# A graph transformer layer on one core: edges sorted after the norms, keys fed from the projections, one maximum per pair of heads

**Profile.** One profiled execution on the slowest core, in us unless ns is written; L12 is line 12 of the kernel. 1 busy time (PEld: TensorE's weight loads), 2 busy tenths in 40 slices (PEclk: granted clock), 3 DMA queues, 4 the chain that ended last, 5 costly groups with the idle time before them and its releaser, 6 DMA issues. The chain is left out here.

```text
span 1660.2 us, 25112 instructions
## 1 busy us (share of the span) xinstructions
PE 1386.4 (84%) x8834; PEld 1301.0 (78%) x8834; DVE 806.6 (49%) x1494; ACT 629.0 (38%) x1280; POOL 585.4 (35%) x402
## 2 busy tenths in 40 slices
PE   4799985898548886798888549899999999999994
PEld 4699984787536665797777449799999999999994
DVE  7670005666349994323665335523224455555551
ACT  2211115566239873113665412321113444444440
POOL 2147775566250000501111000011610566666653
PEclk9799995787669997898989769999999999999997
DMA  5254233112410002001224352110222777778764
GB/s 168 92 200 143 48 88 87 32 37 71 190 33 0 1 1 103 9 0 47 74 70 104 83 164 59 65 59 20 69 81 108 242 239 241 238 237 237 236 169 76
DMA packets 58866, 175.27 MB, mean 106 GB/s; under 512 B 27701, under 2 KB 34539, under 8 KB 49578
## 3 DMA queue, kind: packets, MB, share of 16 engines
q1 hardware_dynamic: 44231, 135.54, 24.8%
q0 software_dynamic: 14560, 38.69, 10.2%
HBM read 128.44 MB, written 45.57 MB: 105 GB/s over the span
## 5 line engine op out<-in xcount | busy, mean ns | idle before, releaser
L103 PE MATMUL bank<-room 128*128 128x256 f32 (+2 forms) x1092 | 316.4, 290 | 33.0 <-DVE mix_lo L1726 27.6
L104 PE MATMUL bank<-att_lo,room 128*128 128x256 f32 (+1 forms) x972 | 274.3, 282 | 0.0
L103 PEld LDWEIGHTS bank<-room 128*128 128x128 f32 (+1 forms) x1092 | 207.8, 190 | 34.1 <-DVE mix_lo L1726 28.3
L117 POOL DMA_INDIRECT edges<-set_pair,set_row x160 | 202.5, 1266 | 57.5 <-issue 45.5
L104 PEld LDWEIGHTS bank<-att_lo,room 128*128 128x128 f32 x972 | 185.0, 190 | 0.0
L1973 POOL TENSOR_TENSOR lo_d<-raw_d,room 128x2304 fp32r<-128x2304 f32 x19 | 109.8, 5781 | 164.5 <-ACT room L2124 164.5
L105 PE MATMUL bank<-room,lo_g 128*128 128x256 f32 (+1 forms) x486 | 137.6, 283 | 0.0
L105 PE MATMUL bank<-room,lo_u 128*128 128x256 f32 (+1 forms) x486 | 136.6, 281 | 0.0
L103 PE MATMUL bank<-room,unit_h_hi 128*128 128x384 f32 (+1 forms) x324 | 115.6, 357 | 13.2 <-POOL lo_d L1973 8.1
L104 PE MATMUL bank<-lo_d,unit_h_hi 128*128 128x384 f32 (+1 forms) x324 | 110.9, 342 | 0.0
L105 PE MATMUL bank<-room,unit_h_lo 128*128 128x384 f32 (+1 forms) x324 | 110.9, 342 | 0.0
(11 more groups left out here) (315 smaller groups left out, 3676.1 us busy)
## 6 DMA issues: line engine op xcount, KB each, us to landing
raw_d<-in_experts SPq DMA_DIRECT2D x19, 1152.0 KB
staging<-in_experts SPq DMA_DIRECT2D x19, 1152.0 KB, 6.6
raw_u<-in_experts SPq DMA_DIRECT2D x19, 1152.0 KB, 6.8
xn<-room SPq DMA_DIRECT2D x2, 3750.0 KB, 14.8
qk<-stage SPq DMA_DIRECT2D x4, 1875.0 KB
room<-xn POOLq DMA_DIRECT2D x2, 3750.0 KB, 17.0
staging<-in_w_pieces SPq DMA_DIRECT2D x6, 1152.0 KB, 13.1
att_raw<-o_f SPq DMA_DIRECT2D x30, 128.9 KB
```

The lines of the kernel that those rows point to most:

```text
L103: pe.matmul(out, a_hi, b_hi, start=(k == 0), stop=False)
L104: pe.matmul(out, a_hi, b_lo, start=False, stop=False)
L117: pool.indirect_dma_start(m["edges"], bass.IndirectOffsetOnAxis(ap=row[:, u:u + 1], axis=0), pair[:, u, :], None).then_inc(m["scattered"][ ...
```

**Starting point.**

| What | Before |
| --- | --- |
| median of 3 executions | 1663.0 us |
| the profiled execution: its time, its span | 1661.94 us, 1660.2 us |
| busy: PE, DVE, ACT, POOL | 1386.4, 806.6, 629.0, 585.4 us |
| chain that ended last: share of PE | 29% |
| indirect transfers that scatter the edges, line 117 (x160) | 202.5 us busy, 1266 ns each, 57.5 us idle before them |
| last product of the projections, from the timeline of TensorE | ends at 243.0 us |
| first feature product of the keys | 266.37 us |
| last transposes of the keys | 444.57 us, for 2.90 us |
| first comparison with the edge table in the adjacency stage | 486.72 us |

**Reference program.**

```
xn  = layernorm(x)                         # x: 1250 x 768
deg = count(dst) + 1                       # 20000 edges, and a loop on each node
g   = segment_sum((xn @ W)[src] / sqrt(deg[src] * deg[dst]), dst) + b
q, k, v = split(xn @ w_qkv.T)              # 12 heads of 64
phi(z)  = 1/16 * (exp(z*s @ proj.T - diag(z) - max) + 1e-4)   # 256 features
                     # max: per row for queries, one over all keys and heads for keys
att = phi(q) @ (phi(k).T @ v) / (phi(q) @ sum(phi(k)))
x   = x + g + att @ w_proj.T + b_proj
x   = x + shared_and_routed_experts(layernorm(x))   # top 2 of 8, and 2 shared
```

**Patch.** In the first stage the rows of x are loaded over 128 partitions, the source and destination lists are loaded behind the first two weight pieces, and VectorE runs the norms of all tiles first and the edges behind them. The first weight piece is halved in two parts by ScalarE and VectorE (before: whole, by ScalarE and GpSimd). The scan that ranks edges no longer restarts at each group by a mask: it runs on, and the sum up to the group before (`sooner`) is subtracted. The product that sums the groups stands behind tile 4 of the second piece (before: behind tile 9 of the first). The first keys and a zero-padded pair of projections are loaded while the last two pieces are computed. In the keys, both heads of a pair share the row maximum, one exponential covers both, the squares go from GpSimd to ScalarE and the weighing of the values to VectorE, the sums of the values trail the features by 15 tiles instead of waiting for the whole pair inside it, the loop is written out, and all remaining 88 edge columns are sent under them. The final scaling and its transposes run head by head. In the queries the squares are made earlier and the diagonal products are spread over five tiles.

```diff
-SENT_FIRST = [16] * 5 + [8]
-SENT_STEP = 9
-SENT_LAST = [9, 9]
+SENT_FIRST = [16] * 4 + [8]
+SENT = SENT_FIRST + [15] * 4 + [14] * 2
...
 def rank_marked(dve, own, pe_ready, s, per):
-    own(dve.tensor_tensor_scan(s["rank"].rearrange(flat), s["keep_on"].rearrange(flat),
-                               s["hot"].rearrange(flat), 0.0, ALU.mult, ALU.add))
-    dve.tensor_copy(s["total"], s["rank"][:, :, per - 1]).then_inc(pe_ready, 1)
+    ones = s["ones"][:, 0:1].broadcast_to([TP, groups * per])
+    own(dve.tensor_tensor_scan(s["rank"].rearrange(flat), ones, s["hot"].rearrange(flat), 0.0, ALU.mult, ALU.add))
+    dve.memset(s["sooner"][:, 0:1], 0.0)
+    own(dve.tensor_copy(s["sooner"][:, 1:groups], s["rank"][:, 0:groups - 1, per - 1]))
+    dve.tensor_tensor(s["total"], s["rank"][:, :, per - 1], s["sooner"], ALU.subtract).then_inc(pe_ready, 1)
...
-    SORT_AT = NT - 1
+    SORT_AT = NT + 4
...
-                sp.dma_start(x_in[:, 2 * p:2 * p + 2, :], a["x_rows"][:, 2 * p:2 * p + 2, :]).then_inc(x_loaded[p], 16)
+                sp.dma_start(rows[:, at], a["x_rows"][:, at]).then_inc(x_loaded[p], 16)
...
+                if n == NPIECE:
+                    sp.wait_ge(lo_ready, n - 1)
+                    sp.wait_ge(stored[0], 32)
+                    sp.dma_start(m["staging"][:, 0:T], m["qk"][1, 0:P, :]).then_inc(m["k_loaded"], 16)
+                    sp.dma_start(m["staging"][:, T:T + 2 * M], a["proj_pair"]).then_inc(m["k_loaded"], 16)
...
-            for done in stored:
-                sp.wait_ge(done, 8 * NPIECE)
+            sp.wait_ge(stored[0], 8 * NPIECE)
...
+            measure(0)
+            normalise(0)
+            half_low(0)
+            tile_low(0)
+            half_low(1)
+            ...
+            for p in range(1, PAIRS):
+                measure(p)
+                ...
+                normalise(p)
+                ...
+            low(1)
             dve.wait_ge(e_loaded, 32)
             dve.tensor_copy(src_f, src_i)
...
-            measure(0)
-            normalise(0)
-            for p in range(1, PAIRS):
-                ...
-                if p == PAIRS - 3:
-                    own(mark_groups(dve, s, group, NG, EJ))
-                if p == PAIRS - 2:
-                    rank_marked(dve, own, totals_ready, s, EJ)
+            own(mark_groups(dve, s, group, NG, EJ))
+            rank_marked(dve, own, totals_ready, s, EJ)
+            low(2)
             dve.wait_ge(sums_ready, 1)
             place_items(dve, own, s, NG, EJ, EPAD)
...
 def adjacency(nc, m):
-            for n in range(len(SENT_FIRST) + HP, len(sent)):
-                send_edges(pool, m, sum(sent[0:n]), sent[n], n % 2, n + 1, at[n % 2])
...
 def keys(nc, m):
+            for hp in range(HP):
+                n = len(SENT_FIRST) + hp
+                send_edges(pool, m, sum(SENT[0:n]), SENT[n], n % 2, n + 1, 16 * sum(SENT[n % 2:n:2]))
+            pool.wait_ge(product, TILES)
+            pool.wait_ge(summed, (HP - 1) * NT)
             for h, part in enumerate((m["xn_hi"], m["xn_lo"])):
                 pool.dma_start(part.rearrange("p k t -> p (k t)"), m["xn"][h]).then_inc(m["xn_back"], 16)
...
+            def exponential(g):
+                act.wait_ge(maxed, g + 1)
+                act.wait_ge(e_lo_r, g + 1)
+                act.activation(e_f[g % 4][:].rearrange("p j f -> p (j f)"), banks[g % 4][0:TP, :], ACT.Exp,
+                               bias=neg_max[g // NT % 2][:, g % NT:g % NT + 1]).then_inc(exped, 1)
...
+            def maximum(g):
+                hp, i = g // NT, g % NT
+                dve.wait_ge(product, g + 1)
+                dve.tensor_reduce(neg_max[hp % 2][:, i:i + 1], banks[g % 4][0:TP, :], X, ALU.max,
+                                  negate=True).then_inc(maxed, 1)
...
+            for g in range(TILES):
+                ...
+                features(pe, m, banks[g % 4], k_hi[hp % 2], k_lo[hp % 2], i).then_inc(product, 1)
+                if hp:
+                    diagonal(hp, i)
+                ...
+                if hp >= 1 and i % HALF >= 2:
+                    plain_sums(2 * (hp - 1) + i // HALF, PLAIN[i % HALF - 2])
+                if g >= SUM_LAG:
+                    sum_heads(g - SUM_LAG)
...
 def queries(nc, m):
-                if live(s) and s % NT == 8 and s // NT + 1 < HP:
-                    diagonal(s // NT + 1)
+                if live(s) and 4 <= s % NT <= 8 and s // NT + 1 < HP:
+                    diagonal(s // NT + 1, [2 * (s % NT - 4), 2 * (s % NT - 4) + 1])
```

More of the change, by code:

```diff
@@ L253, in table_rows, with slot_buffers @@
     return dve.scalar_tensor_tensor(s["row"], s["part"], float(cols), s["col"], ALU.mult, ALU.add)
[L256 removed]
+def slot_buffers(m, ctx, name, groups, per, wide, row=None):
     k = m["keep"]
@@ L265, in slot_buffers @@
     }
-    for n in ("total", "batches", "upto", "base"):
+    for n in ("total", "batches", "upto", "base", "sooner"):
         s[n] = k(f"{name}_{n}", [TP, groups], F32, ctx)[:]
@@ L302, in norm_and_projections @@
         pair = m["edge_pair"]
[L304 to L307, removed]
+        src_f, dst_f, tile_f, chunk_f, group = [keep(n, [TP, EJ], F32, ctx)[:] for n in (
+            "src_f", "dst_f", "tile_f", "chunk_f", "group")]
         src_i, dst_i = src_f.bitcast(I32), dst_f.bitcast(I32)
-        group = keep("group", [TP, EJ], F32, ctx)[:]
-        s = slot_buffers(m, ctx, "edge", NG, EJ, wide, rank, m["edge_row"][:])
+        s = slot_buffers(m, ctx, "edge", NG, EJ, wide, m["edge_row"][:])
         s["sums"] = banks[7][0:TP, 0:2 * NG]
@@ L410, in tokens @@
                     for k in range(KB):
+                        if n == 0 and i == 0:
+                            pe.wait_ge(half_lo, k // (KB // 2) + 1)
                         last = three_products(
@@ L469, in _ @@
             root(0)
-            high(0)
+            act.wait_ge(w_loaded[0], 16)
+            for half in HALVES:
+                act.activation(w_hi[0][:, half], raw[0][:, half], ACT.Copy).then_inc(half_hi, 1)
             tile_high(0)
+            tile_high(1)
             root(1)
-            tile_high(1)
             for i in range(NT):
@@ L1059, in _, with high @@
         def _(act):
-            act.wait_ge(p_scaled, 1)
-            act.activation(m["proj_hi"][:], proj_in[:], ACT.Copy).then_inc(p_hi_ready, 1)
             act.sem_inc(exped, 4)
-            act.sem_inc(sums_read, 1)
-            def high(hp, v):
-                act.wait_ge(k_loaded, 16 * (hp + 1))
-                act.activation(k_hi[v][:], k_in, ACT.Copy).then_inc(k_hi_r, 1)
-            def weights(hp, v):
-                act.wait_ge(neg_r, hp + 1)
-                act.wait_ge(shifted, 2 + hp + 1)
-                for j in range(2):
-                    act.activation(weight[v][:, :, j], shift[v][:, :, j], ACT.Exp, scale=-1.0,
-                                   bias=neg_top[v][0:TP, j:j + 1]).then_inc(weight_r, 1)
+            def high(hp):
+                act.wait_ge(k_loaded, 16 * (hp + 2))
+                if hp >= 2:
+                    act.wait_ge(product, (hp - 1) * NT)
+                if hp == 0:
+                    act.activation(k_hi[0][:, 0:FIRST], k_in[:, 0:FIRST], ACT.Copy).then_inc(first_hi, 1)
+                    act.activation(k_hi[0][:, FIRST:T], k_in[:, FIRST:T], ACT.Copy).then_inc(k_hi_r, 1)
+                    return
+                act.activation(k_hi[hp % 2][:], k_in, ACT.Copy).then_inc(k_hi_r, 1)
@@ new lines, in square, with weights @@
+            def square(hp):
+                if hp >= 2:
+                    act.wait_ge(diag_done, hp - 1)
+                act.activation(k_sq[hp % 2][:], k_in, ACT.Square).then_inc(k_sq_r, 1)
+            def weights(hp):
+                act.wait_ge(neg_r, hp + 1)
+                act.wait_ge(shifted, hp + 1)
+                if hp >= 2:
+                    act.wait_ge(v_w_r, hp - 1)
+                act.activation(weight[hp % 2][:], shift[hp % 2][:], ACT.Exp, scale=-1.0,
+                               bias=neg_top[hp % 2][0:TP, :]).then_inc(weight_r, 1)
@@ new lines, in _ @@
+            act.wait_ge(k_loaded, 32)
+            act.activation(m["proj_hi"][:], proj_in[:], ACT.Copy, scale=NORM).then_inc(first_hi, 1)
+            high(0)
+            square(0)
+            for g in range(TILES):
+                hp, i = g // NT, g % NT
+                exponential(g)
+                if g:
+                    e_high(g - 1)
+                if hp >= 1 and i == 1:
+                    weights(hp - 1)
+                if hp >= 1 and i == 3:
+                    values(hp - 1)
+                if hp >= 2 and i == 0:
+                    read_head(2 * (hp - 2))
+                if hp >= 2 and i == 5:
+                    read_head(2 * (hp - 2) + 1)
+                if hp + 1 < HP and i == 7:
+                    high(hp + 1)
+                if hp + 1 < HP and i == 8:
+                    square(hp + 1)
@@ new lines, in shift_by_diagonal, with scale @@
+            def shift_by_diagonal(hp):
+                v = hp % 2
```

(160 more changed lines are left out.)

391 lines of the change are left out of this document (149 added, 242 removed).

**After the run.** Change in run time: -6.6%.

The changed kernel takes 1553.17 us (median of 4 executions, 1551.94 to 1554.46) against 1663.18 us before (4 executions): ratio 0.9341, 95% interval 0.9324 to 0.9357. That is 110 us less, where 83 us were forecast, and it lies just under the range of 1556 to 1612 us.

The account below looks back on a forecast made before the run. TensorE was taken to bound the stages concerned, with holes cut by other engines. Gains of 14 + 15 + 30 + 5 + 16 + 3 = 83 us gave 1580 us, 8 times in 10 between 1556 and 1612.

Parts of the forecast that it names:

- Queries: Query stage: 3 us gained, with no reason given.
- First stage: Projections: norms ahead of the edge sorting give some 22 us back, less about 8 us waiting at group sums; net 14 us.
- new wait of 8 us at the group sums: First stage: later sorting and group sums behind tile 4 of the second piece make TensorE wait about 8 us.
- Adjacency: Adjacency stage: TensorE's 24.2 us wait for edge-table comparisons goes; second weight halves and the tokens' return then limit; 16 us gained.
- just within: Keys: GpSimd's 15 sends of about 1.5 us per pair of heads were said to just fit the pair's time.
- Into the keys: Before the first key feature: keys loaded ahead leave some 8 us of the 19.2 us wait; 15 us gained.
- Keys: Key pairs: with sums trailing, 22 us per pair instead of 27, 18.7 us TensorE's share at full clock; 30 us gained.
- the tail: End of the keys, with its head by head scaling: 5 us gained.
- The way to the other side: Group-sum hole and sends outlasting keys leave clock 0.64 through projections: costs 92 us, ends at 1672; slower by over 0.2%: 0.03.

**Why the prediction was right in direction and too cautious.**

The change saves 110 us because it takes holes out of TensorE's time in three places of nearly equal size: the keys (35 us between first and last feature), the queries (31 us) and the first stage (29 us). The largest cause that a run isolates is the lag of the division in the queries: with it alone put back the kernel took 1590.6 us instead of 1553.2.

**Queries: forecast 3 us, measured 30.7. This is the step that failed.** The forecast put the stage at 3 us and gave no reason. It passed over two numbers of the change that the diff above leaves out, the lags at which GpSimd divides the heads and ScalarE copies the result (17 and 21 tiles behind the pair's first tile before, 22 and 26 after). The division hangs on a chain of transfers: heads stored, divisors loaded, inverses stored and loaded (GpSimd waited 140.2 us for the last of them before). ScalarE runs in program order, so the exponentials of the next tiles waited for it: 25.4 us inside the pairs before, 0 after. With only the lags put back this wait was 32.7 us, TensorE's clock 0.83 instead of 1.00, and the time 37 us longer. With only the squares and the diagonal products put back it was 1553.5 us, so beside the new lags these did nothing measurable; TensorE's wait for the first squares was 7.9 us before and 8.0 after. The wait for the division stood in the trace before, on ScalarE and not on TensorE: TensorE's own rows named VectorE's halves (20.7 us), which were only the last link.

**First stage: forecast 14 us, measured 29.0.** The forecast took 22 us for norms ahead of the edges, less a new wait of 8 us at the group sums; that wait was 3.6 us. The term left out is the shape of the loads. With the rows of x loaded over 125 partitions again, the projections ended 11.2 us later (225.2 instead of 214.0 us), and VectorE waited 13.2 us for rows instead of 4.9. The other 17.8 of the 29.0 us are near the 14 forecast. The same term makes the 10.7 us of the graph stage, for which nothing was forecast, although the change loads its rows over 128 partitions too (which the lines of the diff above don't show): with 125 partitions put back it took 119.7 us instead of 109.4, near the 120.1 of before. The transfers used 0.32 of the engines at 135 to 137 GB/s with 125 partitions and 0.98 at 421 GB/s with 128.

The Trainium skill has the rule, on the page "DMA: Bandwidth & Descriptors", section "Why a DMA increments its semaphore by 16 and not by 1": a copy uses the largest number of engines up to 16 that divides the slowest dimension of both its sides. Worked out from that, 125 partitions go over 5 engines and 128 over 16. The trace agrees: 5/16 is 0.31, and 0.32 was measured; shared out over 5 and over 16 engines, 136 and 421 GB/s are 27 and 26 GB/s for each.

**Adjacency: forecast 16 us gained, measured 13.8 us lost.** It was right that the long wait for the edge table goes (24.2 us before, at most 4.9 after). Inside the stage the 16 us came: from its first product to the first of the graph stage it took 172.1 us instead of 187.9. The loss lies ahead of it. It was wrong that 15 sends per pair of heads, at about 1.5 us each, fit "just within" a pair of 22 us: that makes 22.5 us by the forecast's own figures, and it measured 25.1 to 27.4, since a send took up to 2.5 us where most took 1.19 and each set begins with copies. The 88 sends lasted 150.2 us, the last one ended at 375.7 us, 9.4 us behind TensorE's last transpose, and the reload of the tokens stood behind it in GpSimd's program and held the end of the block until 398.35. The return of the tokens was named as a limit, but not that it would start only there. TensorE waited 37.0 us where it had waited 7.5. With the reload alone issued by SyncE this wait was 14.3 us and the kernel took 1531.9 us: 21 us are lost by the order of GpSimd's program and not by its work.

**Into the keys: forecast 15 us, measured 12.7.** Loading the first keys under the projections did what was said: 10.7 us remain between the last product and the first feature, of 23.4.

**Keys: forecast 30 us for the pairs and 5 for the tail, measured 35.1 and 4.5.** The full clock that was assumed came, from the third pair on (0.96 to 1.00 from 253 us; 0.81 over the fourth pair before), and not in the second pair (0.69). But the mechanism named for it, sums that trail the features, is a small part. With the sums bunched again the features took 126.2 us, with the values also weighed late 135.7, against 117.2 changed and 152.3 before. So the spread is worth 9.1 us, and the earlier values 9.5 more when undone on top of it (one run). Of the 9.1 us, 5.7 lie in the second pair, where TensorE was busy throughout at a clock of 0.65: there the spread gains by moving products out of a slow pair, not by sparing a wait. The other 16.6 us lie in what was not taken apart: the shared maximum and single exponential, the squares and the next keys' load, and the written-out loop. Which of them it is stays open. A gain in this stage is also not paid in full: with the sums bunched, 9 us slower there, the kernel took 1549.7 us against 1553.2, since GpSimd's sends and reload now end the block.

**The way to the other side,** a clock near 0.6 through the projections, did not come: the granted clock was 0.94 from 50 to 80 us, around the wait at the group sums, and 1.00 behind it. The sends did outlast the keys, as the forecast feared there, and cost what is said above.

In sum the two missed sizes (queries +28, loads about +22) outweighed the missed sign (adjacency -30), and the rest came to 5 us more than forecast. Terms that miss by 20 to 30 us in both directions left a total 27 us off, so part of its nearness is luck.

**What to carry to other kernels.**

Read the waits of every engine that runs several jobs in program order, not only those of the busiest one: TensorE's rows named VectorE, but the stop was ScalarE at the end of a chain of transfers, and five tiles more of lag took it out. For each transfer that moves work under another stage, ask what stands behind it in the same queue's program: here a reload stood behind the last of 88 sends. And look at the number of partitions of each large load, where padding 125 to 128 tripled its rate. (The rows of x are padded where the inputs are prepared, outside the measured program.)

**What the runs showed of the hardware.**

- A load of 3.75 MB over 125 partitions moved at 135 to 137 GB/s with 0.32 of the transfer engines busy, over 128 partitions at 421 GB/s and 0.98. In the first stage the four later loads of rows also held the issuing engine: SyncE needed 11.9 us for them with 125 partitions and 2.1 us with 128.
- TensorE's granted clock in the queries was 1.00 from 720 to 815 us where ScalarE did not stop for the division, and 0.82 to 0.87 from 720 to 845 us where it stopped 6.3 to 6.8 us in each pair. The 32.7 us of its waiting went with 36.8 us more from first diagonal to last product.
- In the second pair of the keys TensorE was busy 27.9 of 27.9 us at a granted clock of 0.65 with the sums bunched, and 21.6 of 22.2 us at 0.69 with them spread; the third pair ran at 1.00 in both.
- An indirect send of one column took GpSimd mostly 1.19 us and 0.30 us to the next, in the keys as in the adjacency stage of the kernel before, but up to 2.5 us at times: the mean over all 160 was 1.31 us, and with the copies of each set the 88 sends of the keys took 1.71 us each. The block ended 21.5 us after the second reload's issue where GpSimd issued it last, and 2.9 us after the last send where SyncE had issued it before.
